# A recommender's two layers: one weight chunk in halves, left-over weights issued at another place, bursts placed anew, spare products, the last chunk whole

## Chip, cores and metric

The kernel runs on one core of a Trainium2 chip. The metric is the device time of one execution in microseconds; of several executions the median counts. Five engines matter: TensorE (PE, its weight loads PEld), VectorE (DVE), ScalarE (ACT), GpSimd (POOL) and SyncE (SP), which only issues transfers.

## What is computed

```python
B, M, N, D, C = (1024, 100, 5000, 256, 625)
bipr = jnp.zeros((b, n + 1), jnp.float32)
bipr = bipr.at[jnp.arange(b)[:, None], x].set(1.0)
bipr = bipr[:, :-1]
h = bipr @ W1.T + b1
return h @ W2.T + b2
```

Each of 1024 rows has 100 ids between 0 and 5000. The row of 0s and 1s that the ids set is multiplied with two layers of weights, 5000 x 256 and 256 x 625. An id that occurs twice in a row counts once.

## The kernel before, in words

**Tiles.** The batch is cut into 8 tiles of 128 rows, numbered 0 to 7. An id is split into a high digit (0 to 39) and a low digit (0 to 127). For each row VectorE makes one-hot vectors of both digits for the 100 ids (`one_hot`, line 345, tile `hot`); TensorE multiplies the two (`count`, line 516: one small product a row, 64 rows or fewer in a burst, into the PSUM tile `counts`), which gives a 128 x 40 table of how often each id occurs; ScalarE takes the sign of it (`to_bits`, line 428, tile `bits`). The table is the row of 0s and 1s, with the low digit on the partitions.

**First layer.** TensorE multiplies the bits of a tile with the weights, one product for each of the 40 high digits (`first_layer`, line 545). The weights w1 are kept as two parts side by side: a high part that ScalarE rounds (`split_high`, line 419) and a low part, the rest, that POOL subtracts (`split_low`, line 259); tile `w_parts`. One product of 512 columns does both parts. The weights arrive in 10 chunks of 4 high digits, loaded by SP (line 215). Chunk 3's low part is made by TensorE itself (`whole_to_psum`, `less_high_part`, lines 525 and 531) and copied by ScalarE (`take_low`, line 453). For tile 0 the products go chunk by chunk, each behind a wait for its low part (`first_tile`, line 557, chunks in the order 0, 1, 2, 4, 5, 3, 6, 7, 8); chunk 9 is multiplied in two passes of 256 columns, the high part first (`first_tile_part`, line 566).

**Left-over ids.** 5000 is 39 x 128 + 8. For tiles 1 to 6 the last 8 ids do not go through TensorE: SP stores their bits to memory and reads them back turned (`turn_left_bits`, lines 227 and 232, tiles `left_dram` and `left_bits`), POOL multiplies them with the 8 weight rows `w_left` and sums (lines 285 and 292), and adds the sum to the high half of the first layer (`add_left`, line 298). ScalarE issues the four loads of `w_left` (`load_left`, line 462), each 256 KB, a row sent to all 128 partitions.

**Second layer.** ScalarE copies the high half of the sum (`take_high`, line 437), VectorE adds the low half (`add_halves`, line 360), TensorE transposes it (line 573), ScalarE copies it with the bias (`take_hT`, line 443), TensorE multiplies it with w2 (`products`, line 578), VectorE adds b2 (`finish`, line 368), SP stores. VectorE waits for w2, b1 and b2 (semaphore `small_landed`) before tile 2's first one-hot block; TensorE waits for it before tile 1's first product.

**What sets the order.** Each engine runs one list, written out by hand, and waits at semaphores. On VectorE two one-hot blocks a tile run two tiles ahead. On TensorE the counts of tile t + 2 and the second layer of tile t are put between the products of tile t + 1: the table `HI_BEFORE[t]` (line 53) says after how many products the first and the second burst of counts come; the second layer stands just ahead of the second burst, the transposes just behind the first. Tile 0's counts come in four bursts of 32 rows, the last in steps of 11, 11, 6 and 4 rows; tile 1's in bursts of 64, 32 and 32 rows. `counts` has four slots, so a count waits until ScalarE has read the one four steps earlier. `keep_warm` (line 522) multiplies the identity with itself; the result is not used.

Of the kernel before, what the change touches and what calls it, by code (L numbers as in the profile page):

```python
# [45 lines left out]
TENSOR_CHUNK = 3  # L46
POOL_CHUNKS = [c for c in range(CHUNKS) if c != TENSOR_CHUNK]

# [4 lines left out]
HI_BEFORE = [(21, 32), (21, 32), (20, 32), (19, 32), (17, 32), (15, 31)]  # L53
WARM_UP = 14
KEEP_WARM = 8

assert len(HI_BEFORE) == TILES - 2 and TILES % 2 == 0
assert LEFT == 8 and CHUNK_HI * CHUNKS == HI and 12 * HI <= BANK

# [25 lines left out]
def recommender(nc, ids, w1, b1, w2, b2, out):  # L85
# [4 lines left out]
    with ExitStack() as ctx:  # L90
# [158 lines left out]
        def _(pool):  # L249
# [7 lines left out]
            def split_low(c):  # L257
                pool.wait_ge(w_high_ready, c + 1)
                nc.gpsimd.tensor_tensor(w_parts[:, chunk(c), 1, :], w1_s[:, chunk(c), :],  # L259
                                        w_parts[:, chunk(c), 0, :].bitcast(f32), ALU.subtract)\  # L260
                    .then_inc(w_low_ready, 1)
# [154 lines left out]
        def _(act):  # L416
            def split_high(c):
                act.wait_ge(w_landed[c], 16)
                nc.scalar.activation(w_parts[:, chunk(c), 0, :], w1_s[:, chunk(c), :], ACT.Copy)\  # L419
                    .then_inc(w_high_ready, 1)  # L420
# [56 lines left out]
            burst_to_bits(0, 2)  # L477
            burst_to_bits(0, 3)
            for c in range(5, CHUNKS - 2):
                split_high(c)  # L480
            take_low()
            split_high(CHUNKS - 2)
            burst_to_bits(1, 0)
            load_left(0)
            split_high(CHUNKS - 1)
            load_left(2)
            load_left(4)
            burst_to_bits(1, 1)
            load_left(6)
# [14 lines left out]
        def _(pe):  # L504
            def count(t, burst):
                made = 0
                for lo, hi in bursts_of(t)[burst]:
                    if blocks_until(t, hi - 1) > made:
                        made = blocks_until(t, hi - 1)
                        pe.wait_ge(hot_ready, made)  # L510
                    step = steps_until(t, lo) - 1
                    if step >= COUNT_SLOTS:

                        pe.wait_ge(bits_ready, step - COUNT_SLOTS + 1)
                    for r in range(lo, hi):
                        last = nc.tensor.matmul(counts[:, step % COUNT_SLOTS, (r - lo) * HI:(r - lo + 1) * HI],  # L516
                                                hot[:, r, 0:LO], hot[:, r, LO:LO + HI], start=True, stop=True)
                    last.then_inc(counted, 1)
# [8 lines left out]
            def less_high_part():  # L527
                pe.wait_ge(minus_made, 1)
                pe.wait_ge(w_high_ready, TENSOR_CHUNK + 1)
# [21 lines left out]
            def first_tile(c):  # L551
                if c == TENSOR_CHUNK:
                    pe.wait_ge(tensor_low_ready, 1)
                else:
                    pe.wait_ge(w_low_ready, POOL_CHUNKS.index(c) + 1)
                for k in range(c * CHUNK_HI, (c + 1) * CHUNK_HI):
                    nc.tensor.matmul(acc[:, 0:BANK], bits[:, 0, k, :], w_parts[:, k].rearrange("p x d -> p (x d)"),  # L557
                                     start=(k == 0), stop=False)

            def first_tile_part(c, part):  # L560
                if part == 0:
                    pe.wait_ge(w_high_ready, c + 1)
                else:
                    pe.wait_ge(w_low_ready, POOL_CHUNKS.index(c) + 1)
                for k in range(c * CHUNK_HI, (c + 1) * CHUNK_HI):
                    last = nc.tensor.matmul(acc[:, part * D:(part + 1) * D], bits[:, 0, k, :], w_parts[:, k, part, :],
                                            start=False, stop=(part == 1 and (k + 1) % CHUNK_HI == 0))
# [29 lines left out]
            for burst in range(len(EARLY_BURSTS)):  # L597
# [8 lines left out]
                elif burst == 2:  # L606
                    less_high_part()
            pe.wait_ge(bits_ready, steps_until(0))
# [9 lines left out]
            first_tile_part(CHUNKS - 1, 0)  # L618
            first_tile_part(CHUNKS - 1, 1).then_inc(acc_ready, 1)
# [54 lines left out]
```

## Time and profile before

| | |
|---|---|
| Median of 3 runs | 138.72 us (137.64 to 138.82) |
| Profiled execution | 138.16 us, of which span 136.4 us |
| TensorE busy | 129.6 us (95%) |
| VectorE busy | 112.5 us (82%) |
| POOL busy | 77.2 us (57%) |
| ScalarE busy | 63.2 us (46%) |
| Chain that ended last, by engine | PE 57%, POOL 13%, DVE 13%, DMA 10%, ACT 3% |

The span is the profiled time from the first to the last instruction; the rest of the 138.16 us lies around it. The busy time of TensorE is modelled, and neighbouring products overlap in the record, so a share near 100% says that there are few gaps, not that the array is at its peak. A row of a timeline merges like instructions that follow each other: start, time from the first's start to the last's end, and in brackets the idle time of the engine before them with what ended it.

### The profile page before, as it was taken

Reading aid. Unit: us, or ns where it says so; the run is one execution under the profiler, and the core shown is the slowest. Engines: PE = TensorE matmul, PEld = TensorE weight load, DVE = VectorE, ACT = ScalarE, POOL = GpSimd, SP = SyncE. Lnnn points to the kernel's source line nnn. Section 1 sums busy time; section 2 is a strip of 40 time slices with the busy share of each in tenths; the row PEclk is TensorE's granted clock in tenths of the full one; section 3 lists DMA queues with packets and bytes.
Section 4 is the critical chain, followed back from the end, with each engine's and each line's share of the span. In section 5 each row is a group of like instructions: output and inputs, shape, how many; then the busy total and the mean of one; then the engine's idle time right before and its main releaser. Section 6 shows DMA issues by size and latency. Waiting matters only on the chain.

```text
span 136.4 us, 3402 instructions
## 1 busy us (share of the span) xinstructions
PE 129.6 (95%) x1476; PEld 106.3 (78%) x1476; DVE 112.5 (82%) x102; ACT 63.2 (46%) x136; POOL 77.2 (57%) x50
## 2 busy tenths in 40 slices
PE   4999699999999999999999999999999999999991
PEld 4985478778878888688878887888878787888870
DVE  3999999999999959999999999999989994210032
ACT  4498899941445317170817153534526270711110
POOL 2699969970007989942993299426961199320000
PEclk9999999999999999999999999999999999999998
DMA  3999994273801210021002100021002100200004
GB/s 72 368 348 349 352 286 174 59 86 84 86 2 6 95 1 5 0 97 6 0 0 91 10 0 5 16 79 6 0 0 100 4 0 5 94 0 0 0 10 178
DMA packets 14810, 10.48 MB, mean 77 GB/s; under 512 B 6996, under 2 KB 13544, under 8 KB 14796
## 3 DMA queue, kind: packets, MB, share of 16 engines
q1 hardware_dynamic: 13564, 9.09, 22.9%
q10 hardware_dynamic: 1232, 1.18, 5.5%
q8 instruction: 11, 0.18, 0.5%
q14 instruction: 3, 0.02, 0.0%
HBM read 7.69 MB, written 2.58 MB: 75 GB/s over the span
## 4 chain that ended last, share of the span: by engine, by line
PE 57%; POOL 13%; DVE 13%; DMA 10%; ACT 3%; issue 1%; POOLq 0%
PE acc L545 34%; PE counts L516 12%; DVE hot L345 11%; POOL w_parts L259 7%; DMA left_dram<-bits 6%; PE fin L578 5%; POOL left_terms L292 3%; PE acc L578 3%; POOL left_terms L285 3%; ACT bits L428 2%; DMA left_bits<-left_dram 2%; DMA ids_i<-ids 2%; PE counts L583 1%; PE acc L573 1%; PE acc L557 1%
## 5 line engine op out<-in xcount | busy, mean ns | idle before, releaser
L345 DVE TENSOR_TENSOR hot<-lows,digit_bank 100x8192 bf16<-100x8192 bf16 (+4 forms) x22 | 71.4, 3246 | 0.1
L428 ACT ACTIVATE bits<-counts 128x480 fp32r<-128x480 f32 (+3 forms) x97 | 43.4, 541 | 51.1 <-PE counts L516 51.0
L545 PE MATMUL acc<-w_parts,bits 128*128 128x512 f32 x274 | 66.1, 395 | 0.0
L545 PEld LDWEIGHTS acc<-w_parts,bits 128*128 128x128 f32 x274 | 50.4, 188 | 10.3 <-issue 0.2
L285 POOL TENSOR_TENSOR left_terms<-w_left,left_bits 128x2048 f32<-128x2048 f32 x6 | 21.6, 3604 | 21.2 <-DMA left_bits<-left_dram 21.1
L516 PEld LDWEIGHTS counts<-hot 100*128 100x128 bf16 x1024 | 27.8, 96 | 6.7 <-DVE hot L345 4.3
L516 PE MATMUL counts<-hot 100*128 100x40 bf16 x1024 | 29.4, 180 | 1.2 <-DVE hot L345 0.9
L292 POOL TENSOR_TENSOR left_terms<-left_terms 128x1024 f32<-128x1024 f32 (+2 forms) x18 | 26.3, 1463 | 1.4
L345 DVE TENSOR_TENSOR hot<-highs,digit_bank 100x2560 bf16<-100x2560 bf16 (+4 forms) x22 | 24.5, 1114 | 0.0
L259 POOL TENSOR_TENSOR w_parts<-w_place,w_parts 128x1024 fp32r<-128x1024 f32 x9 | 21.2, 2383 | 1.4 <-ACT w_parts L419 1.4
L360 DVE TENSOR_TENSOR h<-acc,h_high 128x256 f32<-128x256 f32 x8 | 3.4, 419 | 13.6 <-ACT h_high L437 8.1
L298 POOL TENSOR_TENSOR h_high<-h_high,left_terms 128x256 f32<-128x256 f32 x6 | 4.4, 733 | 15.7 <-ACT h_high L437 15.7
L419 ACT ACTIVATE w_parts<-w_place 128x1024 fp32r<-128x1024 f32 x10 | 10.3, 1071 | 1.4 <-DMA w_place<-w 1.4
L557 PE MATMUL acc<-w_parts,bits 128*128 128x512 f32 x36 | 9.3, 402 | 0.8 <-ACT bits L428 0.6
L578 PE MATMUL fin<-w_s,hT 128*128 128x369 f32 x28 | 10.0, 473 | 0.0
L522 PE MATMUL acc<-ident 128*128 128x128 f32 x44 | 7.4, 342 | 1.7 <-POOL ident L254 1.7
L557 PEld LDWEIGHTS acc<-w_parts,bits 128*128 128x128 f32 x36 | 6.5, 188 | 2.5 <-POOL w_parts L259 0.7
L522 PEld LDWEIGHTS acc<-ident 128*128 128x128 f32 x44 | 7.0, 254 | 1.7 <-POOL ident L254 1.7
L443 ACT ACTIVATE hT<-acc,b_s 128x128 f32<-128x128 f32 x16 | 5.2, 398 | 5.7 <-PE acc L573 5.7
L578 PE MATMUL acc<-w_s,hT 128*128 128x256 f32 x28 | 7.2, 378 | 0.0
L368 DVE TENSOR_TENSOR y<-fin,b_s 128x369 f32<-128x369 f32 x7 | 3.8, 538 | 4.1 <-PE acc L578 2.6
L578 PEld LDWEIGHTS fin<-w_s,hT 128*128 128x128 f32 x28 | 5.2, 189 | 2.0
(47 smaller groups left out, 46.0 us busy)
## 6 DMA issues: line engine op xcount, KB each, us to landing
w_place<-w SPq DMA_DIRECT2D x10, 512.0 KB, 8.3
out<-y SPq DMA_DIRECT2D x7, 312.5 KB, 2.5
w_left<-w ACTq DMA_DIRECT2D x4, 256.0 KB, 9.4
w_s<-w SPq DMA_DIRECT2D x1, 625.0 KB, 9.1
b_s<-b SPq DMA_DIRECT2D x1, 312.5 KB, 9.3
ids_i<-ids SPq DMA_DIRECT2D x1, 300.0 KB
out<-y ACTq DMA_DIRECT2D x1, 128.0 KB, 2.1
out<-y SPq DMA_DIRECT2D x1, 128.0 KB, 2.1
```

The costliest lines, as they stand in the source:

```text
L259: nc.gpsimd.tensor_tensor(w_parts[:, chunk(c), 1, :], w1_s[:, chunk(c), :], w_parts[:, chunk(c), 0, :].bitcast(f32), ALU.subtract)\
L285: nc.gpsimd.tensor_tensor(left_terms[:, :, :], w_left[:, :, :], left_bits[:, t % 2, :].unsqueeze(2).broadcast_to([TILE, LEFT, D]), ALU.mult)\
L292: nc.gpsimd.tensor_tensor(left_terms[:, 0:many, :], left_terms[:, 0:many, :], left_terms[:, many:2 * many, :], ALU.add).then_inc(left_chai ...
L345: last = nc.vector.tensor_tensor(hot[:, lo:hi, at:at + width].rearrange("m b (v w) -> m b v w", w=2), digits[:, rows, :].unsqueeze(2).broa ...
L419: nc.scalar.activation(w_parts[:, chunk(c), 0, :], w1_s[:, chunk(c), :], ACT.Copy)\
L428: nc.scalar.activation(bits[:, t % 2, :, lo:hi], counts[:, (steps_until(t, lo) - 1) % COUNT_SLOTS, 0:(hi - lo) * HI].rearrange("p (b k) -> ...
L443: last = nc.scalar.activation(hT[:, t % 2, c, :], hT_psum[t % 2][:, c, :], ACT.Identity, bias=b1_s[:, c:c + 1])
L516: last = nc.tensor.matmul(counts[:, step % COUNT_SLOTS, (r - lo) * HI:(r - lo + 1) * HI], hot[:, r, 0:LO], hot[:, r, LO:LO + HI], start=Tr ...
L522: nc.tensor.matmul(acc[:, 0:P], ident[:, :], ident[:, :], start=True, stop=True)
L545: last = nc.tensor.matmul(acc[:, half * BANK:(half + 1) * BANK], bits[:, half, k, :], w_parts[:, k].rearrange("p x d -> p (x d)"), start=( ...
L557: nc.tensor.matmul(acc[:, 0:BANK], bits[:, 0, k, :], w_parts[:, k].rearrange("p x d -> p (x d)"), start=(k == 0), stop=False)
L578: return nc.tensor.matmul(products_psum(t, part), hT[:, t % 2, c, :], w2_s[:, c, lo:hi], start=(c == 0), stop=(c == D_HALVES - 1))
```

## The change

Five edits.

1. Chunk 5 (`HALVED_CHUNK`) is split into high and low part in two halves of two high digits. ScalarE does the first half ahead of the last burst of tile 0's bits, the second behind it; POOL does two half subtractions. Waits are counted in parts (`parts_until`).
2. ScalarE issues the four loads of `w_left` earlier in its list.
3. `HI_BEFORE` has other numbers.
4. TensorE gets spare products in three places ahead of tile 0's products: two behind `less_high_part`, one ahead of the last step of tile 0's counts, two behind these counts.
5. Chunk 9 of tile 0 is multiplied like the others, in 512 columns, behind a wait for its low part.

```diff
+HALVED_CHUNK = 5
-HI_BEFORE = [(21, 32), (21, 32), (20, 32), (19, 32), (17, 32), (15, 31)]
+HI_BEFORE = [(23, 32), (21, 32), (19, 32), (17, 32), (16, 31), (15, 31)]
-KEEP_WARM = 8
+KEEP_WARM, KEEP_WARM_BETWEEN = 8, 2
+def parts_of(c):
+    ends = [c * CHUNK_HI, (c + 1) * CHUNK_HI]
+    if c == HALVED_CHUNK:
+        ends.insert(1, c * CHUNK_HI + CHUNK_HI // 2)
+    return [slice(lo, hi) for lo, hi in zip(ends, ends[1:])]
+def parts_until(c, chunks=range(CHUNKS)):
+    return sum(len(parts_of(d)) for d in chunks if d <= c)
...
             def split_low(c):
+                parts = parts_of(c)
+                for n, part in enumerate(parts):
+                    pool.wait_ge(w_high_ready, parts_until(c) - len(parts) + n + 1)
...
             burst_to_bits(0, 2)
+            split_high(HALVED_CHUNK, 0)
             burst_to_bits(0, 3)
-            for c in range(5, CHUNKS - 2):
+            split_high(HALVED_CHUNK, 1)
+            for c in range(HALVED_CHUNK + 1, CHUNKS - 2):
                 split_high(c)
+            load_left(0)
             take_low()
+            load_left(2)
             split_high(CHUNKS - 2)
+            load_left(4)
             burst_to_bits(1, 0)
-            load_left(0)
+            load_left(6)
             split_high(CHUNKS - 1)
-            load_left(2)
-            load_left(4)
             burst_to_bits(1, 1)
-            load_left(6)
             burst_to_bits(1, 2)
...
+                        if t == 0 and hi == TILE:
+                            keep_warm(1)
                         pe.wait_ge(hot_ready, made)
...
                     less_high_part()
+                    keep_warm(KEEP_WARM_BETWEEN)
+            keep_warm(KEEP_WARM_BETWEEN)
             pe.wait_ge(bits_ready, steps_until(0))
...
-            first_tile_part(CHUNKS - 1, 0)
-            first_tile_part(CHUNKS - 1, 1).then_inc(acc_ready, 1)
+            first_tile(CHUNKS - 1).then_inc(acc_ready, 1)
```

**ScalarE, from tile 0's last burst of bits to the left-over loads.** Each row is one or several like instructions; `w_parts<-w_place` are splits of a chunk (4x256) or of half of it (2x256), `bits<-counts` steps of bits, `w_parts<-fin` and `w_parts<-acc` are `take_low`. Before, from the last two steps of tile 0's last burst:

```order
L428 ACTIVATE bits<-counts 128x40x6
L428 ACTIVATE bits<-counts 128x40x4
L419 ACTIVATE w_parts<-w_place 128x4x256 x3
L453 ACTIVATE w_parts<-fin 128x2x256
L453 ACTIVATE w_parts<-acc 128x2x256
L419 ACTIVATE w_parts<-w_place 128x4x256
L428 ACTIVATE bits<-counts 128x40x6
L428 ACTIVATE bits<-counts 128x40x12 x3
L428 ACTIVATE bits<-counts 128x40x11 x2
L462 DMA w_left<-w 128x2x256
L419 ACTIVATE w_parts<-w_place 128x4x256
L462 DMA w_left<-w 128x2x256 x2
```

Now, from the first half of chunk 5:

```order
L436 ACTIVATE w_parts<-w_place 128x2x256
L444 ACTIVATE bits<-counts 128x40x11 x2
L444 ACTIVATE bits<-counts 128x40x6
L444 ACTIVATE bits<-counts 128x40x4
L436 ACTIVATE w_parts<-w_place 128x2x256
L436 ACTIVATE w_parts<-w_place 128x4x256 x2
L478 DMA w_left<-w 128x2x256
L469 ACTIVATE w_parts<-fin 128x2x256
L469 ACTIVATE w_parts<-acc 128x2x256
L478 DMA w_left<-w 128x2x256
L436 ACTIVATE w_parts<-w_place 128x4x256
L478 DMA w_left<-w 128x2x256
```

A half split stands ahead of the burst, the other half behind it; three of the four loads stand ahead of tile 1's first burst (the rows of 6 and 12), where all four stood behind it.

**TensorE, from chunk 3's low part to tile 0's products.** `fin` and `acc` of `w_parts,y_place` are `less_high_part`, `counts<-hot` counts by rows, `acc<-ident` spare products. Before:

```order
L531 MATMUL fin<-w_parts,y_place 128x512
L531 MATMUL acc<-w_parts,y_place 128x512
L516 MATMUL counts<-hot 128x40 x32
L557 MATMUL acc<-w_parts,bits 128x512 x20
L516 MATMUL counts<-hot 128x40 x64
```

Now:

```order
L552 MATMUL fin<-w_parts,y_place 128x512
L552 MATMUL acc<-w_parts,y_place 128x512
L543 MATMUL acc<-ident 128x128 x2
L537 MATMUL counts<-hot 128x40 x28
L543 MATMUL acc<-ident 128x128
L537 MATMUL counts<-hot 128x40 x4
L543 MATMUL acc<-ident 128x128 x2
L578 MATMUL acc<-w_parts,bits 128x512 x20
L537 MATMUL counts<-hot 128x40 x64
```

Tile 0's last counts are cut into 28 and 4 rows with a spare product between, and two spare products stand on either side of them.

**TensorE, from tile 1's last counts to tile 2's second burst.** `acc<-ident,h` are the transposes of tile 0's sum, the rows that write `fin` and `acc` from `w_s,hT` its second layer. Before:

```order
L516 MATMUL counts<-hot 128x40 x32
L566 MATMUL acc<-w_parts,bits 128x256 x8
L545 MATMUL acc<-w_parts,bits 128x512 x21
L516 MATMUL counts<-hot 128x40 x64
L573 MATMUL acc<-ident,h 128x128 x2
L545 MATMUL acc<-w_parts,bits 128x512 x11
L578 MATMUL fin<-w_s,hT 128x369 x2
L578 MATMUL acc<-w_s,hT 128x256 x2
L516 MATMUL counts<-hot 128x40 x64
```

Now:

```order
L537 MATMUL counts<-hot 128x40 x32
L578 MATMUL acc<-w_parts,bits 128x512 x4
L566 MATMUL acc<-w_parts,bits 128x512 x23
L537 MATMUL counts<-hot 128x40 x64
L586 MATMUL acc<-ident,h 128x128 x2
L566 MATMUL acc<-w_parts,bits 128x512 x9
L591 MATMUL fin<-w_s,hT 128x369 x2
L591 MATMUL acc<-w_s,hT 128x256 x2
L537 MATMUL counts<-hot 128x40 x64
```

Eight products of 256 columns have become four of 512; the first counts of tile 2 come after 23 products of tile 1 instead of 21, and nine stand ahead of the second layer instead of eleven. In the later tiles the first counts come after 21, 19, 17, 16 and 15 products (before: 21, 20, 19, 17, 15), and the second layer of tile 4 after 31 instead of 32.

## Rows read from the trace of the kernel before

**Rows 1.** The page: granted TensorE clock in tenths, and GB/s, in 40 slices

```profile
PEclk9999999999999999999999999999999999999998
...
GB/s 72 368 348 349 352 286 174 59 86 84 86 2 6 95 1 5 0 97 6 0 0 91 10 0 5 16 79 6 0 0 100 4 0 5 94 0 0 0 10 178
```

**Rows 2.** Timeline of TensorE, 0 to 62 us: start, length, line, work, [idle before]

```profile
8.14 2.03 PE L522 MATMUL acc<-ident 128*128 128x128 f32 x16
...
15.23 0.97 PE L516 MATMUL counts<-hot 100*128 100x40 bf16 x28 [0.51 <-DVE hot L345]
16.36 0.27 PE L516 MATMUL counts<-hot 100*128 100x40 bf16 x4 [0.16 <-DVE hot L345]
17.20 4.84 PE L557 MATMUL acc<-w_parts,bits 128*128 128x512 f32 x20 [0.58 <-ACT bits L428]
...
23.53 2.07 PE L557 MATMUL acc<-w_parts,bits 128*128 128x512 f32 x8
...
27.70 1.20 PE L557 MATMUL acc<-w_parts,bits 128*128 128x512 f32 x4 [0.26 <-POOL w_parts L259]
28.74 0.98 PE L516 MATMUL counts<-hot 100*128 100x40 bf16 x32
29.57 1.21 PE L566 MATMUL acc<-w_parts,bits 128*128 128x256 f32 x8
30.76 5.05 PE L545 MATMUL acc<-w_parts,bits 128*128 128x512 f32 x21
...
42.20 1.78 PE L516 MATMUL counts<-hot 100*128 100x40 bf16 x64
...
55.98 1.02 PE L578 MATMUL acc<-w_s,hT 128*128 128x256 f32 x4
57.13 1.79 PE L516 MATMUL counts<-hot 100*128 100x40 bf16 x64
```

**Rows 3.** Timeline of ScalarE, 0 to 62 us, same columns

```profile
15.71 1.44 ACT L428 ACTIVATE bits<-counts 128x440 fp32r<-128x440 f32 x4 [0.44 <-PE counts L516]
17.02 2.97 ACT L419 ACTIVATE w_parts<-w_place 128x1024 fp32r<-128x1024 f32 x3
...
29.22 1.39 ACT L428 ACTIVATE bits<-counts 128x440 fp32r<-128x440 f32 x3 [1.90 <-PE counts L516]
```

**Rows 4.** Timeline of GpSimd (POOL), 0 to 62 us

```profile
18.17 11.81 POOL L259 TENSOR_TENSOR w_parts<-w_place,w_parts 128x1024 fp32r<-128x1024 f32 x5 [1.45 <-ACT w_parts L419]
```

**Rows 5.** Timeline of VectorE, 0 to 62 us

```profile
27.21 0.81 DVE L345 TENSOR_TENSOR hot<-highs,digit_bank 100x1280 bf16<-100x1280 bf16 x1
...
33.90 1.48 DVE L345 TENSOR_TENSOR hot<-highs,digit_bank 100x2560 bf16<-100x2560 bf16 x1
...
39.96 1.48 DVE L345 TENSOR_TENSOR hot<-highs,digit_bank 100x2560 bf16<-100x2560 bf16 x1
...
50.92 0.42 DVE L360 TENSOR_TENSOR h<-acc,h_high 128x256 f32<-128x256 f32 x1 [1.53 <-POOL h_high L298]
```

**Rows 6.** Chain that ended last: start us, length us, what

```profile
30.64 8.64 DMA left_dram<-bits
...
47.97 1.30 POOL left_terms L292
```

**Rows 7.** Timeline of TensorE, 56 to 137 us

```profile
102.78 5.27 PE L545 MATMUL acc<-w_parts,bits 128*128 128x512 f32 x22
108.01 1.79 PE L516 MATMUL counts<-hot 100*128 100x40 bf16 x64
```

**Rows 8.** The left-over weights' tile: its issues, and their time to landing

```profile
L462 ACTq DMA_DIRECT2D w_left<-w x4: 375/435/491, 23.7 to 26.5; - x4
...
DMA to landing us min/median/max: 5.5/9.4/11.6
```

**Rows 9.** The biases' tiles: the last issue on SP, and time to landing

```profile
L219 SPq DMA_DIRECT2D b_s<-b x1: 442/442/442, 14.0 to 14.0; - x1
...
DMA to landing us min/median/max: 9.0/9.2/9.3
```

More of the change, by code:

```diff
@@ L257, in split_low @@
             def split_low(c):
[L258 to L261, printed above, removed]
+                parts = parts_of(c)
+                for n, part in enumerate(parts):
+                    pool.wait_ge(w_high_ready, parts_until(c) - len(parts) + n + 1)
+                    nc.gpsimd.tensor_tensor(w_parts[:, part, 1, :], w1_s[:, part, :],
+                                            w_parts[:, part, 0, :].bitcast(f32), ALU.subtract)\
+                        .then_inc(w_low_ready, 1)
             pool.wait_ge(lows_first, 1)
@@ L416, in _, with split_high @@
         def _(act):
-            def split_high(c):
+            def split_high(c, n=0):
+                part = parts_of(c)[n]
                 act.wait_ge(w_landed[c], 16)
-                nc.scalar.activation(w_parts[:, chunk(c), 0, :], w1_s[:, chunk(c), :], ACT.Copy)\
-                    .then_inc(w_high_ready, 1)
+                nc.scalar.activation(w_parts[:, part, 0, :], w1_s[:, part, :], ACT.Copy).then_inc(w_high_ready, 1)
             def to_bits(t, lo, hi):
@@ L528, in less_high_part @@
                 pe.wait_ge(minus_made, 1)
-                pe.wait_ge(w_high_ready, TENSOR_CHUNK + 1)
+                pe.wait_ge(w_high_ready, parts_until(TENSOR_CHUNK))
                 for n in range(2):
@@ L554, in first_tile @@
                 else:
-                    pe.wait_ge(w_low_ready, POOL_CHUNKS.index(c) + 1)
+                    pe.wait_ge(w_low_ready, parts_until(c, POOL_CHUNKS))
                 for k in range(c * CHUNK_HI, (c + 1) * CHUNK_HI):
[L557 to L567, printed above, removed]
+                    last = nc.tensor.matmul(acc[:, 0:BANK], bits[:, 0, k, :],
+                                            w_parts[:, k].rearrange("p x d -> p (x d)"),
+                                            start=(k == 0), stop=(k == HI - 1))
                 return last
```

## Prediction, made before the changed kernel ran

> **What bounds the kernel now.** I read the page first for the clock: the granted TensorE clock stands at 9 tenths or more in all slices but the last [rows 1], so no stage of the profiled execution is slow through the clock. Then the TensorE timeline. From 17.20 us on, TensorE runs nearly without a break: the rows follow each other, and the next one starts about 0.16 us before the one ahead "ends" (28.74 + 0.98 = 29.72, next start 29.57) [rows 2]. So a shorter time can only come from places where TensorE stands still after 17.20, or from an earlier 17.20. Four such places are to be seen:
> (a) 27.70, chunk 8 of tile 0: TensorE waits for POOL's low halves [rows 2]. POOL itself stood still 1.45 us before chunk 5, until ScalarE had made that chunk's high half, the first of the three from 17.02 [rows 3, 4].
> (b) 30.76, the start of tile 1: it waits for the bits of tile 1's last burst, which ScalarE makes from 29.22 to 30.61, just after the counts that begin at 28.74 [rows 2, 3].
> (c) 57.13, the second half of tile 3's counts. The products ahead end at 55.98 + 1.02 = 57.00, so without a wait the counts would start at 56.84: a stall of 0.29 us. What is late is VectorE's one-hot block, which follows the sum of tile 1, and VectorE stood still 1.53 us before that sum, waiting for POOL's left-over terms (50.92) [rows 2, 5]. The chain of waits shows why those were late: the store of the left bits, issued at 30.64, took 8.64 us [rows 6].
> (d) 108.01: the products ahead end at 102.78 + 5.27 = 108.05, so the counts could have started at 107.89; stall 0.12 us [rows 7].
> Ahead of 17.20, TensorE waits for VectorE's one-hot blocks and ScalarE's bits, with idle pieces of 0.51, 0.16 and 0.58 us [rows 2].
>
> **The change, part by part.**
> *Chunk 5 in halves.* ScalarE's first half now stands ahead of the last burst's bits. ScalarE is idle 0.44 us there, until 15.71; three whole splits took 2.97 us, so a half costs about 0.5 us and fits into the idle piece to within 0.1 us [rows 3]. The chunk is in the memory by then: the first four slices of 3.41 us moved (72 + 368 + 348 + 349) x 3.41 = 3.88 MB, and ids plus six chunks are 3.25 MB [rows 1]. POOL can now start chunk 5 at 18.17 - 1.45 = 16.72. A half costs it between 1.18 us (half of 11.81 / 5 = 2.36) and 1.30 us (its addition of 128x512) [rows 4, 6]; I take 1.30, the same shape. The second half's high part is ready about 0.5 us after the burst's bits end (15.71 + 1.44 = 17.15), so POOL goes on without a pause: chunk 5 done at 19.3, 6 at 21.7, 7 at 24.0, 8 at 26.4, 9 at 28.7. Chunks 7 and 8 are eight products for TensorE, and eight unbroken products took 2.07 - 0.16 = 1.91 us from 23.53. A 32-row count takes 29.57 - 28.74 = 0.83, so chunk 7 starts at 23.53 + 1.91 + 0.83 = 26.27, and the next count starts at 28.18 instead of 28.74 [rows 2]. VectorE's block for it is done at 27.21 + 0.81 = 28.02 [rows 5], with only 0.1 us to spare. The bits move with the count (29.22 + 1.39 = 30.61 becomes 30.05): tile 1 starts **0.56 us** earlier, at 30.20. If POOL halves cost 2.36 each, chunk 8 would be done at 28.5 and the term would be nothing.
> *Last chunk whole.* Eight narrow products took 30.76 - 29.57 = 1.19 us; four wide ones are 1.91 / 8 x 4 = 0.96. TensorE is done with them at 28.18 + 0.83 + 0.96 = 29.97, but the bits arrive at 30.05, so the gain lies beside that wait: **nothing**. POOL's chunk 9 (28.7) is there before TensorE wants it (29.01).
> *Spare products.* Five spares are ten records. Sixteen took 2.03 us, so two spares are about 0.5 us and one 0.25 [rows 2]. Two go into the 0.51 us before 15.23, one into the 0.16 before 16.36, two into the 0.58 before 17.20. The middle one is too long by 0.1, but ScalarE is still busy with the burst's third step when the last count ends. I take **nothing**; if none of the overlaps hide, 0.1 + 0.1 + 0.1 = 0.3 us is lost.
> *Left-over weights sooner.* The four loads were issued between 23.7 and 26.5, each 0.38 to 0.49 us on ScalarE's queue, and the last landed 11.6 us after its issue, at 38.1: 14.4 us from first issue to last landing [rows 8]. The bits' store issued at 30.64 landed at 39.28, 1.2 us behind that, so the store waited for these loads [rows 6]. Now the first load follows chunk 7's split (ScalarE is there between 17.5 and 19.5, half a microsecond ahead of the three splits' old end) [rows 3], and the last, behind tile 1's first burst, keeps about 23.7. With the same 14.4 us the loads land at 32 to 34. If they have to wait for SP's own last load (14.0 + 9.3 = 23.3) [rows 9], they land at 23.3 + 14.4 = 37.7 at the latest. I take 34, since the two queues' transfers need not exclude each other. Then the store lands at 35.2 instead of 39.28, and the way back and POOL's sums behind it are as much sooner; VectorE's 1.53 us of waiting goes, and the counts of (c) could start at 57.13 - 1.53 = 55.6. TensorE, 0.56 us ahead, wants it at 56.84 - 0.56 = 56.28. So the stall of **0.29 us** goes as well. TensorE needs 0.56 + 0.29 = 0.85 us of VectorE's 1.53: the loads must land before 37.2.
> Of the way a queue is shared, first the row: while the loads ran, the store of SP's queue lay unserved until they were done [rows 6, 8]. The Trainium skill (DMA: Bandwidth & Descriptors, Queues, rings and completion order) says that each DMA engine goes round-robin between the queues that have work, a packet at a time. That speaks against moving the loads into the time of SP's weights, since both would be stretched; by it TensorE's time would be that of the slower-side rival below if the stretch passed 6 us, and the forecast's otherwise.
> *Bursts placed anew.* The number of products does not change. Tile 2's first counts come after 23 products of tile 1, not 21: 30.20 + 23 x 0.233 (4.89 / 21) = 35.55; VectorE's block is done at 33.90 + 1.48 = 35.38 [rows 5], so no wait, where 21 would have waited 0.35. The counts after that come at 42.20 - 0.56 = 41.64 against 39.96 + 1.48 = 41.44 [rows 2, 5]. In the later tiles the counts move up by one or two products, 0.23 or 0.47 us; VectorE is 55.6 against 56.28, 0.7 us, ahead from (c) on. At (d) 23 products lie between the counts instead of 22, 0.23 us more time for VectorE: the **0.12 us** go.
> Sum: 0.56 + 0.29 + 0.12 = **0.97 us**. The profiled execution took 138.16 us (span 136.4 and 1.8 around it): 137.2 by its own time. The median of the three runs is 138.72 and their mean 138.39; the profile lies below both. I set the sum against the mean: **137.4 us**.
>
> **Rivals.**
> *Left-over terms still late.* If the loads land at 37.7, VectorE's block is 0.4 us sooner where 0.85 are needed, and TensorE stalls 0.45 at (c); with no earlier landing all of the first term is given back there, and only (d) is left. Gain 0.1 to 0.5, time 137.9 to 138.3. For: the store's 8.64 us show that a transfer can stand behind the other queue. Against: it asks for complete exclusion.
> *Slower: the second layer's weights late.* w2, b1 and b2 land at 23.3 now [rows 9]; VectorE wants them before tile 2's first block, at about 29.5 (28.02 and the four small operations that cut the ids) [rows 5], so some 6 us are to spare. If the four loads took the engines wholly first, until 32 at the earliest, and SP's transfers then took the 5 us that they now take after 18.5, they would land at 37: 7.5 us late, 145 us. It is slower by over 1% from a landing at 29.5 + 0.97 + 1.4 = 31.9 on. Against: SP's loads were all issued by 14.4, before the first left-over load, and an even share would stretch the 5 us that remain after 18.5 to 10, which ends at 28.5.
> *ScalarE held by issuing.* Three loads stand ahead of tile 1's first burst of bits now. If each kept ScalarE for its 0.38 to 0.49 us, that burst would come 1.3 us later less the half split gained, 0.8 us, and TensorE, which has four count slots and waits for the bits of the earlier ones, with it: the whole first term is gone, or 0.3 us of it if only the spares are in the way. Gain 0.2 to 0.7, time 137.7 to 138.2. Against: the page counts the issues apart from ScalarE's busy time, and nothing in it shows ScalarE waiting for one.
> *The timed runs lose something that the profile doesn't show.* They spread over 1.2 us, and TensorE is idle in three pieces before 17.20. If the clock falls there in some executions, the spares would hold it, and the time would be the fastest run's less the sum: 137.64 - 0.97 = 136.7. Against: in this profile the clock is at its higher level through those pieces [rows 1]. The Trainium skill (TensorE: Matmul & The Clock Gate, Part 1) says that the clock is gated down unless recent activity of the array releases it; this trace shows no fall before the last slice.
>
> **How the numbers follow.** Forecast 0.62 (its own range 137.0 to 137.9); left-over terms late 0.12; ScalarE held or spares in the way 0.09; hidden clock loss removed 0.09; second layer's weights late 0.05; a slowing by something not named 0.03. From 136.3 to 138.7 the first three lie inside with a margin of 0.4 for how runs differ, and most of the fourth; the slower cases and the ends leave some 0.15 to 0.2 out. About 1% is what a measurement of this kernel can tell from no change: 1.4 us, a time below 137.33. The forecast lies at that edge, and its mean shift of 0.97 is short of it; I give 0.27 of its 0.62 to faster. Faster 0.27 + 0.09 = 0.36; slower 0.08; same 0.56.
>
> **What would show it.** Right: POOL's halves from 16.7 with no idle of 1.4 before them; tile 1's products start near 30.2; the store of tile 1's left bits lands by 36; VectorE has no idle before tile 1's sum; TensorE has no gap before the counts near 56.3. Wrong: a TensorE wait for POOL at chunk 8 or 9, a wait for VectorE near 28.1, 35.5 or 41.6 (there VectorE is only 0.1 to 0.2 us ahead), a first product later than 17.3, or SP's last load after 29.

## The result and the profile after

The changed kernel took 136.88 us, the median of four executions (136.85 to 137.23); the kernel before 138.69 (four executions, 137.64 to 138.82). The ratio of the comparison is 0.9899 with a 95% interval of 0.985 to 0.9948: faster by about 1%. The profiled executions stand at 136.88 and 138.16 us. So two shifts need explaining: 1.28 us between the profiled executions and 1.81 us between the medians. Executions differ in their mean granted TensorE clock; where that matters below, those at 0.995 or more ("full clock") and those below it are told apart.

The page of the changed kernel, granted clock in tenths over 40 slices: nothing falls, as in [rows 1].

```profile
span 135.1 us, 3416 instructions
...
PEclk9999999999999999999999999999999999999999
```

Timeline of TensorE, changed kernel (start, length, line, work, [idle before]); compare [rows 2] and, for the last row, [rows 7]:

```profile
15.14 0.97 PE L537 MATMUL counts<-hot 100*128 100x40 bf16 x28
15.96 0.47 PE L543 MATMUL acc<-ident 128*128 128x128 f32 x2
16.28 0.27 PE L537 MATMUL counts<-hot 100*128 100x40 bf16 x4
16.39 0.69 PE L543 MATMUL acc<-ident 128*128 128x128 f32 x4
17.12 4.83 PE L578 MATMUL acc<-w_parts,bits 128*128 128x512 f32 x20
...
26.18 2.07 PE L578 MATMUL acc<-w_parts,bits 128*128 128x512 f32 x8
28.09 0.98 PE L537 MATMUL counts<-hot 100*128 100x40 bf16 x32
28.92 1.17 PE L578 MATMUL acc<-w_parts,bits 128*128 128x512 f32 x4
30.12 5.50 PE L566 MATMUL acc<-w_parts,bits 128*128 128x512 f32 x23
...
56.19 1.78 PE L537 MATMUL counts<-hot 100*128 100x40 bf16 x64
...
106.88 1.79 PE L537 MATMUL counts<-hot 100*128 100x40 bf16 x64
```

No wait for POOL, VectorE or ScalarE is left from 15.14 on. The 1.28 us of the profiled executions fall into place stage by stage:

| Stretch | before | after | gain |
|---|---|---|---|
| start to tile 0's first product | 17.20 | 17.12 | 0.08 |
| from there to tile 1's first product | 13.56 | 13.00 | 0.56 |
| from there to the counts of (c) | 26.37 | 26.07 | 0.30 |
| from there to the counts of (d) | 50.88 | 50.69 | 0.19 |

That is 1.13; the rest, 0.15, lies behind the counts of (d). Timeline of GpSimd, changed kernel:

```profile
7.30 21.29 POOL L275 TENSOR_TENSOR w_parts<-w_place,w_parts 128x1024 fp32r<-128x1024 f32 x10
```

All ten subtractions now run without a pause, the two halves in 1.30 us each; before, the last five had 1.45 us of idle time ahead of them [rows 4]. Timeline of ScalarE, changed kernel: the half split sits ahead of the last burst, and tile 1's last bits start at 28.57, in [rows 3] at 29.22.

```profile
15.05 0.67 ACT L436 ACTIVATE w_parts<-w_place 128x512 fp32r<-128x512 f32 x1
15.63 1.26 ACT L444 ACTIVATE bits<-counts 128x440 fp32r<-128x440 f32 x3
16.71 0.42 ACTq L478 DMA_DIRECT2D w_left<-w  x1
...
18.41 1.08 ACT L436 ACTIVATE w_parts<-w_place 128x1024 fp32r<-128x1024 f32 x1
...
28.57 1.40 ACT L444 ACTIVATE bits<-counts 128x440 fp32r<-128x440 f32 x3 [1.34 <-PE counts L537]
```

The first load is issued at 16.71, although in the list it stands behind the split of chunk 7, which runs from 18.41: the issue went ahead of work that ScalarE still had to do.

The left-over weights' tile, changed kernel (first and last issue), then SP's queue and VectorE's timeline. The read back of the left bits is issued when their store has landed.

```profile
L478 ACTq DMA_DIRECT2D w_left<-w x4: 374/396/425, 16.7 to 23.6; - x4
...
DMA to landing us min/median/max: 6.8/8.4/11.0
```

```profile
30.00 0.30 SPq L241 DMA_DIRECT2D left_dram<-bits  x1
33.01 0.38 SPq L246 DMA_DIRECT2D left_bits<-left_dram  x1
```

```profile
47.83 1.48 DVE L361 TENSOR_TENSOR hot<-highs,digit_bank 100x2560 bf16<-100x2560 bf16 x1
49.23 0.42 DVE L376 TENSOR_TENSOR h<-acc,h_high 128x256 f32<-128x256 f32 x1
```

The store lands 3.0 us after its issue instead of 8.64 [rows 6], and VectorE has no idle time ahead of tile 1's sum, where it had 1.53 [rows 5].

So the profile after agrees with nearly every line of the prediction. What it can't show is whether the terms are worth that in the other executions, and where the 0.53 us come from by which the medians moved more than the profiles.

### The profile page after: what moved, and what is told of

The parts are those of the page before. It is cut to its first block, busy times and chain, and to the rows that moved or that the text cites. A ratio compares the mean times of both kernels' runs of the same rounds, so it can differ in the third digit from the quotient of the medians.

```text
span 135.1 us, 3416 instructions
## 1 busy us (share of the span) xinstructions
PE 129.6 (96%) x1482; PEld 107.0 (79%) x1482; DVE 112.5 (83%) x102; ACT 63.2 (47%) x137; POOL 77.4 (57%) x51
## 4 chain that ended last, share of the span: by engine, by line
PE 86%; DVE 9%; DMA 2%; issue 1%
PE acc L566 47%; PE counts L537 18%; DVE hot L361 7%; PE acc L578 7%; PE fin L591 6%; PE acc L591 4%; DMA ids_i<-ids 2%; PE acc L586 2%; PE counts L596 1%; DVE y L428 1%; PE acc L543 1%; DVE lows L400 0%; DVE ids_i L328 0%; DVE lows_i L326 0%; DVE lows_i L330 0%
## 5 line engine op out<-in xcount | busy, mean ns | idle before, releaser
L566 PE MATMUL acc<-w_parts,bits 128*128 128x512 f32 x274 | 66.2, 395 | 0.0
L566 PEld LDWEIGHTS acc<-w_parts,bits 128*128 128x128 f32 x274 | 50.4, 188 | 10.6 <-issue 0.4
L275 POOL TENSOR_TENSOR w_parts<-w_place,w_parts 128x1024 fp32r<-128x1024 f32 (+1 forms) x10 | 21.3, 2173 | 0.0
L436 ACT ACTIVATE w_parts<-w_place 128x1024 fp32r<-128x1024 f32 (+1 forms) x11 | 10.6, 999 | 1.5 <-DMA w_place<-w 1.5
L543 PE MATMUL acc<-ident 128*128 128x128 f32 x54 | 8.7, 322 | 1.7 <-POOL ident L268 1.7
L578 PE MATMUL acc<-w_parts,bits 128*128 128x512 f32 x40 | 10.1, 399 | 0.0
L543 PEld LDWEIGHTS acc<-ident 128*128 128x128 f32 x54 | 8.1, 231 | 1.8 <-POOL ident L268 1.7
L578 PEld LDWEIGHTS acc<-w_parts,bits 128*128 128x128 f32 x40 | 7.2, 188 | 1.5 <-ACT bits L444 0.2
## 6 DMA issues: line engine op xcount, KB each, us to landing
b_s<-b SPq DMA_DIRECT2D x1, 312.5 KB, 10.2
```

The source lines that it names most:

```text
L275: nc.gpsimd.tensor_tensor(w_parts[:, part, 1, :], w1_s[:, part, :], w_parts[:, part, 0, :].bitcast(f32), ALU.subtract)\
L436: nc.scalar.activation(w_parts[:, part, 0, :], w1_s[:, part, :], ACT.Copy).then_inc(w_high_ready, 1)
L543: nc.tensor.matmul(acc[:, 0:P], ident[:, :], ident[:, :], start=True, stop=True)
L566: last = nc.tensor.matmul(acc[:, half * BANK:(half + 1) * BANK], bits[:, half, k, :], w_parts[:, k].rearrange("p x d -> p (x d)"), start=( ...
L578: last = nc.tensor.matmul(acc[:, 0:BANK], bits[:, 0, k, :], w_parts[:, k].rearrange("p x d -> p (x d)"), start=(k == 0), stop=(k == HI - 1))
```

## Experiments

Three groups of runs on three chips; the kernels of a group share their runs of the kernel before. That kernel, 83 executions in all and 12 more as a run of its own, gives the ground: 48 of the 95 ran at full clock and took 137.47 to 138.11 us (median 137.69), 47 at a lower mean clock took 138.37 to 140.44 (median 138.80). The two sets don't overlap. Eight of the 47, at a mean clock of 0.975, stand apart once more, at 139.66 to 140.44 us; the other 39 (0.984 to 0.994) end at 139.06. Three of the four executions beside the result (138.66 to 138.82) lie in the second.

### The halved chunk

**Chunk 5 whole again** (the changed kernel otherwise):

```diff
-    if c == HALVED_CHUNK:
+    if c == HALVED_CHUNK and HALVES == 2:      # HALVES = 1
...
-            split_high(HALVED_CHUNK, 0)
             burst_to_bits(0, 3)
-            split_high(HALVED_CHUNK, 1)
+            split_high(HALVED_CHUNK)
```

> Chunk 5 whole again, split behind tile 0's last burst; all else as changed. Theory: POOL stands still 1.4 us before chunk 5, TensorE waits for chunk 8 at about 27.3, tile 1 starts 0.56 us later (30.7 instead of 30.1), and nothing makes it up later: 137.4 us. Rival (VectorE, not POOL, sets the start of tile 1): under 0.2 us is lost.

Measured: 138.42 us, ratio to before 1.0008 (0.9978 to 1.0037); 11 of 12 at full clock, median 138.32. Timeline of TensorE of this kernel:

```profile
27.62 1.19 PE L578 MATMUL acc<-w_parts,bits 128*128 128x512 f32 x4 [0.28 <-POOL w_parts L276]
28.66 1.07 PE L537 MATMUL counts<-hot 100*128 100x40 bf16 x32
29.96 1.21 PE L578 MATMUL acc<-w_parts,bits 128*128 128x512 f32 x4 [0.23 <-POOL w_parts L276]
31.01 5.41 PE L566 MATMUL acc<-w_parts,bits 128*128 128x512 f32 x23
```

The wait of (a) is back at 27.62, and a second one for POOL stands at 29.96, because chunk 9 is now multiplied whole behind its low part. Tile 1 starts 0.89 us later than in the changed kernel, not 0.56. Of the other 0.33, that second wait is 0.23; 0.1 lies in the counts from 28.66, which take 1.07 us instead of 0.98 (the last section comes back to it). So the half split carries the largest term, and "last chunk whole" costs 0.23 us where POOL is not early. The time lost is 1.0 us (medians at full clock: 138.32, and 137.31 for the changed kernel on that chip).

**Chunk 9 in two passes again** (the halves stay; `first_tile_part` of the kernel before comes back):

```diff
-            first_tile(CHUNKS - 1).then_inc(acc_ready, 1)
+            first_tile_part(CHUNKS - 1, 0)
+            first_tile_part(CHUNKS - 1, 1).then_inc(acc_ready, 1)
```

> The changed kernel with chunk 9 in two passes of 256 columns again. Theory: TensorE ends them at 28.09 + 0.83 + 1.19 = 30.11 where the bits come at 29.97 and the next product could start at 30.08, so under 0.1 us is lost: 136.9 us. Rival (the gain of whole products reaches the path): 0.2 us lost, 137.1 us.

Measured: 137.43 us, ratio 0.9958 (0.9929 to 0.9988); at full clock in all 12, though spread from 136.84 to 138.23. Part of the spread lies outside the span: the slowest execution has a span of 135.2 us, the fastest one of 135.1. The rest was not followed further. Timeline of TensorE:

```profile
17.12 4.83 PE L578 MATMUL acc<-w_parts,bits 128*128 128x512 f32 x20
...
28.91 1.19 PE L589 MATMUL acc<-w_parts,bits 128*128 128x256 f32 x8
30.11 2.08 PE L566 MATMUL acc<-w_parts,bits 128*128 128x512 f32 x8
```

From the first product to tile 1: 12.99 us, against 13.00 with the chunk whole. By this stretch the edit is worth nothing here, as predicted. The times alone can't say it: the median lies above both values of the expectation, and the changed kernel did not run on this chip.

### The left-over weights' loads

**Loads at their old place** (twice, in two groups):

```diff
-            load_left(0)
             take_low()
-            load_left(2)
             split_high(CHUNKS - 2)
-            load_left(4)
             burst_to_bits(1, 0)
-            load_left(6)
+            load_left(0)
             split_high(CHUNKS - 1)
+            load_left(2)
+            load_left(4)
             burst_to_bits(1, 1)
+            load_left(6)
```

> The four loads of the left-over weights at their old places; all else as changed. Theory: the bits' store lands at about 39 again, VectorE stands still 1.5 us before tile 1's sum, TensorE waits at about 56.2 until 57.05: 0.85 us lost, 0.3 of it what the loads bring and 0.56 what chunk 5 brought and can't keep without them: 137.75 us. Rival (the earlier loads are worth only the 0.29 us of the stall, as an edit by itself): 137.2 us.

> The changed kernel with the four loads at their old places, once more, beside the changed kernel on one chip. Theory F (loads issued from 16.7 us on share the transfer engines with the fetch of TensorE's instructions, which landed at 23 to 24 with late loads and at up to 28.2 with early ones; where it comes after about 28 TensorE runs dry for 0.8 us): 136.9 to 137.2 us, with no execution that stands apart, 0.2 to 0.4 us below the changed kernel's median. Rival (the earlier 137.1 was a chance of six executions, and the loads sooner are worth their 0.29 us): 0.2 to 0.3 us above the changed kernel.

Measured: 137.11 us, ratio 0.9913 (0.9882 to 0.9945), and 136.89, ratio 0.9915 (0.9882 to 0.9948). The changed kernel beside them took 137.46 (0.993, 0.9896 to 0.9964; it has a cause of its own, below) and 136.92 (0.9911, 0.9878 to 0.9944). So the 137.75 us of the first expectation did not come, and the loads' place, of these two, can't be told in the time. SP's queue of the first of the two runs, and of the kernel before profiled once more:

```profile
30.07 0.30 SPq L241 DMA_DIRECT2D left_dram<-bits  x1
37.09 0.38 SPq L246 DMA_DIRECT2D left_bits<-left_dram  x1
```

```profile
30.35 0.30 SPq L227 DMA_DIRECT2D left_dram<-bits  x1
37.45 0.38 SPq L232 DMA_DIRECT2D left_bits<-left_dram  x1
```

The store takes 7.0 and 7.1 us in both: it does wait for the loads. But it lands at 37.1 and 37.5, where the profile that the prediction read has 39.28 [rows 6], and VectorE then has no idle time ahead of tile 1's sum in either. The stall at (c) was a property of one execution. TensorE's rows of that second profile of the kernel before (137.47 us):

```profile
16.92 4.85 PE L557 MATMUL acc<-w_parts,bits 128*128 128x512 f32 x20 [0.57 <-ACT bits L428]
...
30.47 5.00 PE L545 MATMUL acc<-w_parts,bits 128*128 128x512 f32 x21
...
56.50 1.78 PE L516 MATMUL counts<-hot 100*128 100x40 bf16 x64
...
107.30 1.79 PE L516 MATMUL counts<-hot 100*128 100x40 bf16 x64
```

The three stretches of the table above are 13.55, 26.03 and 50.80 us here. Against the changed kernel (13.00, 26.07, 50.69) the first and the third gain stand, 0.55 and 0.11 us, and the second, that of the loads, is gone.

**Loads as early as ScalarE can issue them, and loads on SP's queue** (in both, the four issues are gone from the places where the changed kernel has them):

```diff
             split_high(HALVED_CHUNK, 0)
+            for n in (0, 2, 4, 6):
+                load_left(n)
             burst_to_bits(0, 3)
```

```diff
+            for n in (0, 2, 4, 6):                    # SP, behind its other loads
+                sp.dma_start(w_left[:, n:n + 2, :], ...).then_inc(w_left_landed, 16)
```

> All four loads still earlier, ahead of tile 0's last burst of bits (issue from about 15.6 us). Theory F: the instruction fetch is late in most executions, TensorE dry at about 28.9: 137.4 to 138.0 us in the median. Rival (what stands apart has to do with something else than the loads): as the changed kernel.

> The four loads issued by SP behind its own last load, so that they follow it in one queue from about 23.3 us. Theory F: the fetch lands at 23 to 24 as with late loads, and the loads land at about 36: 136.9 to 137.1 us, no executions apart. Rival (two queues at once are not what delays the fetch, but the loads' traffic as such): the fetch is late and executions stand apart as in the changed kernel.

Measured, earliest: 139.55 us, ratio 1.007 (1.0026 to 1.0114), slower than before; on SP's queue: 136.95, ratio 0.9914 (0.9881 to 0.9947). Timeline of ScalarE, then of TensorE, with the loads earliest:

```profile
14.61 1.35 ACTq L478 DMA_DIRECT2D w_left<-w  x1
...
15.99 1.02 ACTq L478 DMA_DIRECT2D w_left<-w  x2
17.06 1.44 ACT L444 ACTIVATE bits<-counts 128x440 fp32r<-128x440 f32 x4 [1.25 <-PE counts L535]
```

```profile
18.56 4.83 PE L576 MATMUL acc<-w_parts,bits 128*128 128x512 f32 x20 [1.47 <-ACT bits L444]
```

One issue takes 1.35 us instead of about 0.4, and the bits behind the issues start at 17.06 instead of 15.63; the engine put down for that idle time, TensorE, had finished its counts by then, so it is the issuing that held ScalarE. This is the rival "ScalarE held by issuing". It is real where the issues run from 14.1 to 17.0 us, ahead of tile 0's last bits, and costs nothing in the changed kernel, which starts to issue at 16.71.

### The table

**Old numbers of the table**, everything else changed: `HI_BEFORE = [(21, 32), (21, 32), (20, 32), (19, 32), (17, 32), (15, 31)]`.

> The old table of places; all else as changed. Theory: TensorE waits 0.35 us for VectorE at tile 2's first counts (35.0 to 35.35), and 0.12 us at tile 7's first counts again: 137.3 to 137.4 us. Rival (the table only shifts a wait that TensorE makes up later): 136.9 us.

Measured: 137.69 us, ratio 0.997 (0.9943 to 0.9998); all 12 at full clock. Timeline of TensorE of this kernel:

```profile
56.55 1.78 PE L537 MATMUL counts<-hot 100*128 100x40 bf16 x64
...
107.36 1.79 PE L537 MATMUL counts<-hot 100*128 100x40 bf16 x64
```

From (c) to (d): 50.81 us against 50.69, the 0.12 of the sum. The stretch is 50.69 us in all ten profiles with the new numbers and 50.80 to 50.88 in the four with the old ones. In time the table is worth more: the fastest executions differ by 0.46 us (137.39 and, for the changed kernel on that chip, 136.93), the medians at full clock by 0.38 (137.69 and 137.31). The rest can be the wait at tile 2's first counts, where 21 products stand ahead of them. In the profile after, 21 products would end at 30.12 + 4.89 = 35.01, and VectorE's block ends at 33.82 + 1.48 = 35.30: 0.29 us, with the 0.12 some 0.4. This profile doesn't show that wait, since its first product came late (17.51), so it is worked out and not seen.

### The spare products

**The spares taken out of the changed kernel, and put into the kernel before** (the edit of the first; the second adds the same lines to the kernel before):

```diff
-KEEP_WARM, KEEP_WARM_BETWEEN = 8, 2
+KEEP_WARM, KEEP_WARM_BETWEEN = 8, 0
...
-                        if t == 0 and hi == TILE:
-                            keep_warm(1)
```

> The changed kernel without the five spare products. Theory: 136.9 us as with them. Rival (clock held by them): 137.4 us or more in some runs, with a lower granted clock.

> The kernel before with the five spare products and nothing else of the change. Theory: they lie in idle pieces, the time stays within 0.2 us of before. Rival (they hold a clock that some executions lose): the median falls by 0.5 us and the spread of 1.2 us closes.

> The kernel before, once more, with a profile. Theory (its executions differ by where they start, not by what TensorE does after the first product): 138.2 to 138.8 us, clock at its higher level throughout, the stretch from the first product of tile 0 to the last store as long as in the first profile. Rival (a clock loss in the idle pieces ahead of 17.2 in some executions): a profile or a run with a lower granted clock there and a time 0.5 us or more above 138.2.

Measured on one chip: without spares 138.81 us, ratio 1.0026 (0.9988 to 1.0065); spares alone 137.77, ratio 0.9977 (0.9949 to 1.0004); the kernel before as a run of its own 137.89, ratio 0.9997 (0.9963 to 1.0031), full clock in 7 of 12. Timeline of TensorE without spares:

```profile
15.13 0.97 PE L535 MATMUL counts<-hot 100*128 100x40 bf16 x28 [0.52 <-DVE hot L361]
16.26 0.27 PE L535 MATMUL counts<-hot 100*128 100x40 bf16 x4 [0.16 <-DVE hot L361]
17.13 6.41 PE L576 MATMUL acc<-w_parts,bits 128*128 128x512 f32 x20 [0.60 <-ACT bits L444]
...
31.70 0.47 PE L564 MATMUL acc<-w_parts,bits 128*128 128x512 f32 x1
```

Stretches of the same execution, and of the changed kernel (window, its length, busy time of each engine, granted clock behind POOL's, DMA share, GB/s):

```profile
13.00:17.00 4.00, 2.79 (x67) 2.11 (x66) 4.00 (x8) 4.00 (x11) 4.00 (x3) 1.00 1.10 350
17.40:20.80 3.40, 3.40 (x9) 2.65 (x9) 3.40 (x3) 3.40 (x6) 3.40 (x3) 0.50 1.06 283
```

```profile
17.40:20.80 3.40, 3.40 (x16) 2.79 (x16) 3.40 (x3) 3.40 (x6) 3.40 (x3) 1.00 1.06 284
```

The first product starts on time, but behind idle pieces of 0.52, 0.16 and 0.60 us the granted clock is 0.50, the lower level of 1.2 GHz, from 17.4 to 20.8, and the 20 products take 6.41 us where they took 4.83. Tile 1 starts 1.58 us later than in the changed kernel. The clock's fall is not there in every execution: the profile before has idle pieces of the same size [rows 2] and no fall [rows 1], and so has its second one (mean clock 1.0). At full clock the spares bring nothing: alone 137.77 us, the kernel before on that chip 137.68 (19 executions). Executions below full clock:

| Kernel | below full clock |
|---|---|
| before, all runs | 47 of 95 |
| changed, without spares | 9 of 12 |
| before, with spares | 0 of 12 |
| all with spares (before or changed), without "loads earliest" | 3 of 89 |
| "loads earliest": idle 1.47 us behind the spares | 5 of 12 |

Taking the spares out brings the falls, putting them in takes the falls away. Two things were not seen: no profile of the kernel before shows a fall, so that it lies in the same place there is inferred; and the three executions with spares that fell all the same took 140.3 to 140.7 us, 2.4 to 3.1 us more than the full-clock median of their run; no profile shows where.

### The changed kernel once more

> The changed kernel once more, beside its variants on one chip. Theory (three stalls of TensorE removed, 0.56 + 0.29 + 0.12 us, and 0.1 at 65.09 that the sum left out): 136.9 us, 1.1 to 1.3 us below the profiled execution of before. Rival (part of the 1.8 us between the medians is a loss that only some executions of before have): the same time here, but the distance to before again larger than the stalls account for.

> The changed kernel, for the comparison. Theory F: a group of executions at 136.9 to 137.1 and others 0.4 to 1.0 us above, at the full granted clock; median 137.2 to 137.5. Rival: all executions at full clock within 0.3 us.

Measured 137.46 us (0.993, 0.9896 to 0.9964; two of 12 below full clock, at 140.3 and 140.4) and 136.92 (0.9911, 0.9878 to 0.9944). The profile of the first took 137.94 us; its TensorE timeline:

```profile
28.04 0.83 PE L537 MATMUL counts<-hot 100*128 100x40 bf16 x26
29.70 0.31 PE L537 MATMUL counts<-hot 100*128 100x40 bf16 x6 [0.83 <-issue]
```

TensorE stands still 0.83 us in the middle of 32 like counts, and no row of an engine releases it. The second has 0.28 us at the same instruction (29.12), at a time of 137.30. The profile after has none. "Theory F" of the last expectations puts this down to a late transfer of instructions; the last section compares all profiles on it. Its times did not come out: with the loads late, on SP's queue and unchanged, medians and slowest executions agree within 0.1 us (slowest 137.39, 137.29, 137.30), and "loads earliest" was slower than it said, through the issues. No variant was clearly faster than the changed kernel: with loads late 136.89, on SP's queue 136.95, unchanged 136.92, side by side.

## Why the prediction was right or wrong

The forecast was 137.4 us, the measurement 136.88: inside the range, and below the likeliest case's own (137.0 to 137.9). The chances leaned to no difference, because the sum stopped at 0.97 us. That the time lies so well inside the range is partly luck. A term of 0.29 us doesn't hold in most executions, a loss of 1.1 us that the sum doesn't have was removed beside it, and how much of that loss a median shows hangs on which executions it is taken from: three of the four of before had it, while on the three chips of the experiments the median of before was 138.11, 137.89 and 138.45.

- **Chunk 5 in halves, 0.56:** right in size and path (13.00 against 13.56 us, and 13.55 in the second profile of before; a half costs POOL the 1.30 us that was taken; undone, 0.89 lost, of which 0.56 are this term).
- **Last chunk whole, nothing:** right (12.99 and 13.00), as long as POOL is early.
- **Loads sooner, 0.29:** the mechanism was right and the term was not. The store stood behind the loads and now doesn't (8.64 to 3.0 us), and the profiled pair shows 0.30. But the step "the store lands at 39.28" was taken from one execution as if it held for all. In three other profiles with late loads it landed at 37.1 to 37.5, in a fourth (spares alone) at 38.85, and none has a stall at (c), though in the fourth VectorE still waits 1.17 us ahead of tile 1's sum; moving the loads back cost nothing that can be measured (136.89 and 136.92). Nearest to the truth is 0 in most executions. The first load also went out earlier than the prediction took it, at 16.71 us and not behind chunk 7's split between 17.5 and 19.5.
- **Bursts placed anew, 0.12:** right at (d), 50.81 to 50.69. Beside it the table keeps the halves' gain: the prediction names 0.35 us of waiting that 21 products would have brought (its own figures give 35.38 - 30.20 - 4.89 = 0.29), and didn't count it to the table, rightly, since the sum has it only once.
- **Spares, nothing:** this step failed. The prediction asked only what the spares cost in TensorE's gaps (indeed nothing: the first product starts at 17.12). They are worth about 1 us in the executions whose clock falls, about half of all. The rival "the timed runs lose something that the profile doesn't show" named this and gave 136.7; it got 0.09 because the one profile showed full clock [rows 1]. One execution says nothing about the others; the times did: 137.64 beside 138.72 and 138.82 is a gap of 1.1 us, and the 95 executions fall into two groups with none between 138.11 and 138.37. The Trainium skill (TensorE: Matmul & The Clock Gate, Part 1), by which the clock is gated down unless recent activity of the array releases it, agrees with the run without spares, at 0.50 behind the idle pieces; that the same pieces bring no fall in half of the executions of before is what the runs add.
- **The two effects together.** Forecast and that rival are not exclusive. At full clock, before takes 137.57 and the changed kernel 136.92 on one chip: 0.65 us, against 0.56 + 0.12 = 0.68 of the terms that held. The fall adds 138.80 - 137.69 = 1.1 us to the median execution of before. The sum, 1.8, is the shift of the medians; with a median of before from the other set it would have been about 0.7.
- **A fall costs the changed kernel more:** 1.58 us at the first products, 1.1 in the kernel before. Worked out, not seen: when tile 0's products come 1.58 us late, POOL has caught up at chunk 8, so the 0.56 us of waiting are not paid on top (1.58 - 0.56 = 1.02). By this the halves without the spares bring nothing in such executions; measured, the changed kernel without spares is even slower there (139.02, the median of the nine, beside 138.72 of the 17 of before on that chip), and the 0.3 stays open.
- **The rivals.** "Left-over terms still late" didn't come (store landed at 33.0, bound 37.2). "The second layer's weights late" was far off; the biases' tiles of the changed kernel show:

```profile
L233 SPq DMA_DIRECT2D b_s<-b x1: 432/432/432, 14.0 to 14.0; - x1
...
DMA to landing us min/median/max: 9.2/9.7/10.2
```

They landed at 14.0 + 10.2 = 24.2 us, 0.9 later than before [rows 9], with VectorE wanting them at 29.5. Over all profiles that is hardly more than the scatter: 23.3 to 25.5 with the loads late, 24.2 to 26.4 with them early. The Trainium skill's rule (DMA: Bandwidth & Descriptors, Queues, rings and completion order), by which queues with work are served in turn, agrees with these loads: between 21.0 and 23.5 us SP's queue moved 0.37 MB and ScalarE's 0.42. It doesn't agree with the store of the left bits, which lay behind the loads of the other queue in all five profiles with late loads (7.0 to 8.6 us to landing, 1.2 to 3.0 in the nine others); there the measurement decides. "ScalarE held by issuing" was seen only with the issues two microseconds earlier than the change puts them.

## What to carry to other kernels

Before adding up stalls of one profile, look whether the times of the runs fall into groups; a gap of 1% between executions is a term of its own, and the profile shows only the group that it came from. A stall that hangs on when a transfer lands is worth its size only if the landing repeats: take a second profile before counting it. A transfer moved to an earlier place can delay others that no line of the kernel asks for, so compare all queues of the page. Small useless products in the gaps ahead of a run of large ones cost nothing when they end before the operands come, and can hold the clock.

## What the runs showed of the hardware

- **The clock falls, or doesn't, behind the same idle pieces.** Idle pieces of 0.5, 0.16 and 0.6 us among small products left the granted clock at full in two profiles of the kernel before and brought 0.50 over 17.4 to 20.8 us in the one without spares. One or two spare products in each piece took the kernel before from 47 executions below full clock in 95 to none in 12.
- **Issuing can be slow.** A transfer's issue on ScalarE's queue took 0.37 to 0.50 us in most rows and 1.35 at 14.61 us, when SP was still issuing its own last load; ScalarE's bits came late by it. SP's issue of the last bias, at 13.8 to 14.7 us, took 0.43 or 0.44 us in seven profiles and 1.19 to 1.67 in the seven others. Two of these seven have the left-over loads late, so ScalarE's issues are not what makes it slow; what does was not found.
- **TensorE can stop for nothing that its rows name, and a transfer of instructions goes with it.** The page lists transfers of instructions on queues of their own. The second of those on q8, 16 KB, ended at 22.9 to 24.2 us in the five profiles with the loads late and at 25.0 to 28.7 in the nine others. In four of the nine the 27th of tile 1's last 32 counts comes late: by 0.83 and 0.28 us of idle time in the changed kernel's second and third profile, by 0.1 in "chunk 5 whole" and "loads earliest". There the transfer ended at 28.17, 27.71, 28.06 and 28.66, and the 27th count began 1.4 to 1.6 us behind it; in the ten profiles without a pause it began 1.8 us or more behind. So the early loads delay this transfer, and a late transfer goes with the pause in every profile; that it brings TensorE's own instructions is inferred. Its price is small in the median: on one chip 136.89 us late and 136.92 early, on the other 137.11 and, at full clock, 137.31.
- **The first stage varies by itself.** Tile 0's first product came at 17.12 in the profile after and at 17.43, 17.48 and 17.51 in the profiles of the loads late (second run), of the loads on SP and of the old table. There the 28 spare products at the very start take 6.25 to 6.34 us instead of 4.96. TensorE has all but made that up by the counts at 13.1 to 13.2, but ScalarE's bits have not (the last ones of tile 0 start at 15.90 to 16.00 instead of 15.63), and the first product waits for them; in the first of the three that goes with 137.32 us where the median is 136.89. Timeline of TensorE, changed kernel, then loads late:

```profile
1.74 4.96 PE L543 MATMUL acc<-ident 128*128 128x128 f32 x28 [1.74 <-POOL ident L268]
```

```profile
1.74 6.25 PE L543 MATMUL acc<-ident 128*128 128x128 f32 x28 [1.74 <-POOL ident L268]
```
